# A tile's result placed directly behind the next tile's products, and one weight operation per step, in an expert layer with sorted tokens

### Which function is being tuned?

```python
logits = xt @ router_w.T
probs = softmax(logits); topk_w, topk_idx = top_k(probs, 2)
topk_w = topk_w / sum(topk_w)
comb = einsum('tk,tke->te', topk_w, one_hot(topk_idx, 8))
for e in range(8):
    gate = silu(xt @ Wg[e].T)
    up = xt @ Wu[e].T
    out = out + gate * up @ Wd[e].T * comb[:, e:e + 1]
x = x + gb * out
```

### What does the change do?

Nothing of the arithmetic changes, only order and waits:

- VectorE: `result(c-1)` stands behind `mult_pieces(c)` and `power_scale`, ahead of `low` and `lows(c)`; in the last step it stays at the end. The last instruction of a `power_scale` is no longer followed by a wait; it counts a new semaphore `powers_ok`, for which the next `power_scale` waits.
- The tables hold one high and one low per step, up to step 12 (two lows in steps 0 and 1), and squares behind `act_hi`. ALL_PREPARED goes from 11 to 14.
- GpSimd: in the loop the order is scatter j, `unscales(j+3)`, `slot_weights(j+2)`, gather j+4; the small products wait for `powers_ok`. At the start gather 0, three unscales, gathers 1 to 3, and two slot weights in place of three.
- The number of row buffers gets a name, ROWS_RING, and stays 4.

```diff
+ROWS_RING = 4
-ALL_PREPARED = 11
+ALL_PREPARED = 14
...
-        TILE_NORM = {1: [(4, W1_OF)], 3: [(4, W2_OF)], 4: [(5, W1_OF)], 6: [(5, W2_OF)], 7: [(6, W1_OF)], 9: [(6, W2_OF)],
-                     10: [(7, W1_OF)], 11: [(7, W2_OF)]}
-        TILE_HIGH = {1: [(4, 0)], 3: [(4, 2)], 4: [(5, 0)], 6: [(5, 2)], 7: [(6, 0)], 9: [(6, 2)], 10: [(7, 0)], 11: [(7, 2)]}
-        TILE_SQUARES = {0: [(4, 0)], 2: [(4, 2)], 5: [(5, 2)], 8: [(6, 2)]}
-        TILE_HIGH_END = {1: [(4, 1)], 4: [(5, 1)], 7: [(6, 1)], 10: [(7, 1)]}
-        TILE_SQUARES_END = {0: [(4, 1)], 2: [(5, 0)], 3: [(5, 1)], 5: [(6, 0)], 6: [(6, 1)], 8: [(7, 0)], 9: [(7, 1)], 10: [(7, 2)]}
-        TILE_LOW = {0: [(3, 1)], 1: [(3, 2)], 2: [(4, 1)], 5: [(5, 1)], 8: [(6, 1)], 11: [(7, 1)]}
-        TILE_LOW_END = {0: [(2, 2)], 1: [(4, 0)], 3: [(4, 2)], 4: [(5, 0)], 6: [(5, 2)], 7: [(6, 0)], 9: [(6, 2)], 10: [(7, 0)],
-                        11: [(7, 2)]}
+        TILE_NORM = {1: (4, W1_OF), 2: (4, W2_OF), 3: (5, W1_OF), 5: (5, W2_OF), 6: (6, W1_OF), 8: (6, W2_OF), 9: (7, W1_OF),
+                     11: (7, W2_OF)}
+        TILE_HIGH = {2: (4, 1), 3: (4, 2), 4: (5, 0), 5: (5, 1), 6: (5, 2), 7: (6, 0), 8: (6, 1), 9: (6, 2), 10: (7, 0), 11: (7, 1),
+                     12: (7, 2)}
+        TILE_SQUARES = {0: [(4, 0), (4, 1)], 1: [(4, 2)], 2: [(5, 0), (5, 1)], 3: [(5, 2)], 4: [(6, 0)], 5: [(6, 1)], 6: [(6, 2)],
+                        7: [(7, 0)], 8: [(7, 1)], 9: [(7, 2)]}
+        TILE_LOW = {**TILE_HIGH, 0: (3, 1), 1: (3, 2)}
...
-                for unit in at_tile(TILE_HIGH, c):
-                    high(*unit)
-                for unit in at_tile(TILE_SQUARES, c):
-                    squares(*unit)
+                if c in TILE_HIGH:
+                    high(*TILE_HIGH[c])
...
-                for unit in at_tile(TILE_HIGH_END, c):
-                    high(*unit)
-                for unit in at_tile(TILE_SQUARES_END, c):
+                if c == 1:
+                    high(4, 0)
+                for unit in TILE_SQUARES.get(c, []):
                     squares(*unit)
...
                 ve.wait_ge(s["norm_done"], NTH[e, of] + 1)
+                if NTH[e, of]:
+                    ve.wait_ge(s["powers_ok"], NTH[e, of])
...
             def tile_step(c):
                 mult_pieces(c)
-                for prep in at_tile(TILE_NORM, c):
-                    power_scale(*prep)
-                for unit in at_tile(TILE_LOW, c):
-                    low(*unit)
+                if c in TILE_NORM:
+                    power_scale(*TILE_NORM[c])
+                if c and not last(c):
+                    result(c - 1, (c - 1) % 2)
+                if c in TILE_LOW:
+                    low(*TILE_LOW[c])
                 lows(c)
                 if c == 0:
                     slot_weights()
-                for unit in at_tile(TILE_LOW_END, c):
-                    low(*unit)
-                if c:
+                    low(2, 2)
+                if c == 1:
+                    low(4, 0)
+                if last(c):
                     result(c - 1, (c - 1) % 2)
...
             def unscales(j):
                 e = po.value_load(tile_ei[0:1, j:j + 1], min_val=0, max_val=E - 1)
+                po.wait_ge(s["powers_ok"], NTH[place_by(j), W1_OF] + 1)
...
             def slot_weights(j, e):
+                po.wait_ge(s["powers_ok"], NTH[place_by(j), W2_OF] + 1)
...
-            for j in range(4):
-                gather(j)
+            gather(0)
             po.wait_ge(s["tile_ok"], 1)
             chosen = [unscales(j) for j in range(3)]
+            for j in range(1, ROWS_RING):
+                gather(j)
...
-                if j + 4 < SLOT_TILES:
-                    gather(j + 4)
                 if j + 3 < SLOT_TILES:
-                    slot_weights(j + 3, unscales(j + 3))
+                    chosen.append(unscales(j + 3))
+                if j + 2 < SLOT_TILES:
+                    slot_weights(j + 2, chosen[j + 2])
+                if j + ROWS_RING < SLOT_TILES:
+                    gather(j + ROWS_RING)
```

More of the change, by code:

```diff
@@ L340, in layer @@
             expo_ok sub_ok early_ok sel_ok sums_ok cnt_done tile_ok order_ok tokens_ok place_ok table_done source_ok dest_ok wt_ok wt_done weights_ok
-            sumsq_ok norm_done wscale_ok hi_ok lo_ok
+            sumsq_ok norm_done wscale_ok powers_ok hi_ok lo_ok
             gu_done sig_ok act_ok xt_done slot_ok slot_weight_ok unscale_ok act_hi_ok act_lo_ok down_done y_ok""".split()
@@ L345, in layer @@
         staged_in = [sem(f"staged_in{r}") for r in range(STAGED)]
-        xs_in = [sem(f"xs_in{r}") for r in range(4)]
+        xs_in = [sem(f"xs_in{r}") for r in range(ROWS_RING)]
         rows_out = [sem(f"rows_out{r}") for r in range(2)]
@@ L376, in turns @@
                 step(j)
-        def at_tile(table, c):
-            return table.get(c, [])
         def y_bank(c):
@@ L718, in turn_slots @@
             def turn_slots(c):
-                pe.wait_ge(xs_in[c % 4], 16 * (c // 4) + 16)
+                pe.wait_ge(xs_in[c % ROWS_RING], 16 * (c // ROWS_RING) + 16)
                 if c >= 1:
@@ L723, in turn_slots @@
                     pe.wait_ge(s["ident_ok"], 1)
-                rows16 = xs[c % 4][:, 0:D].bitcast(F16)
+                rows16 = xs[c % ROWS_RING][:, 0:D].bitcast(F16)
                 for k in range(4):
@@ L802, in tile_step @@
                     read_expert(c + 1)
-                for prep in at_tile(TILE_NORM, c):
-                    norm(*prep)
+                if c in TILE_NORM:
+                    norm(*TILE_NORM[c])
                 if c == 0:
@@ L1029, in power_scale @@
                     ve.tensor_tensor(up, up, w_product[:], ALU.mult)
-                    link(ve.reciprocal(w_scale[:, at + W_BACK:at + W_BACK + 1], w_product[:]))
+                    ve.reciprocal(w_scale[:, at + W_BACK:at + W_BACK + 1], w_product[:]).then_inc(s["powers_ok"], 1)
                 else:
@@ L1037, in power_scale @@
                     back = w_scale[:, at + W_BACK:at + W_BACK + 1]
-                    link(ve.tensor_tensor(back, back, w_scale[:, at + W_UNSCALE2:at + W_UNSCALE2 + 1], ALU.mult))
+                    ve.tensor_tensor(back, back, w_scale[:, at + W_UNSCALE2:at + W_UNSCALE2 + 1], ALU.mult).then_inc(s["powers_ok"], 1)
             def low(e, m):
@@ L1357, in result @@
                     ve.wait_ge(y_out[r], 16 * (c // 2))
-                ve.scalar_tensor_tensor(y_sb[r], y_bank(c)[:, 0:D], slot_weight[c % 4][:], xs[c % 4][:, GATE:GATE + D],
+                ve.scalar_tensor_tensor(y_sb[r], y_bank(c)[:, 0:D], slot_weight[c % 4][:], xs[c % ROWS_RING][:, GATE:GATE + D],
                                         ALU.mult, ALU.mult).then_inc(s["y_ok"], 1)
@@ L1454, in gather @@
             def gather(j):
-                po.indirect_dma_start(xs[j % 4], None, rows_d, bass.IndirectOffsetOnAxis(source_i[:, j:j + 1], 0),
-                                      bounds_check=last_token, oob_is_err=False).then_inc(xs_in[j % 4], 16)
+                r = j % ROWS_RING
+                po.indirect_dma_start(xs[r], None, rows_d, bass.IndirectOffsetOnAxis(source_i[:, j:j + 1], 0),
+                                      bounds_check=last_token, oob_is_err=False).then_inc(xs_in[r], 16)
             def unscales(j):
                 e = po.value_load(tile_ei[0:1, j:j + 1], min_val=0, max_val=E - 1)
+                po.wait_ge(s["powers_ok"], NTH[place_by(j), W1_OF] + 1)
                 po.tensor_tensor(unscale[j % 4][:], w_scale[:, bass.ds(e * W_COLS, 2)], common[:, G_UNSCALE:G_UP + 1],
@@ L1478, in _ @@
             po.wait_ge(s["source_ok"], 1)
-            for j in range(4):
-                gather(j)
+            gather(0)
             po.wait_ge(s["tile_ok"], 1)
             chosen = [unscales(j) for j in range(3)]
+            for j in range(1, ROWS_RING):
+                gather(j)
             po.wait_ge(s["dest_ok"], 1)
             po.wait_ge(s["weights_ok"], 1)
-            for j in range(3):
+            for j in range(2):
                 slot_weights(j, chosen[j])
```

### Where does the old version spend its time?

One profiled execution on the slowest core, in us unless ns is written; L12 is line 12 of the kernel. 1 busy time (PEld: TensorE's weight loads), 2 busy tenths in 40 slices (PEclk: granted clock), 3 DMA queues, 4 the chain that ended last, 5 costly groups with the idle time before them and its releaser, 6 DMA issues.

```text
span 269.9 us, 6531 instructions
## 1 busy us (share of the span) xinstructions
PE 225.5 (84%) x2380; PEld 189.0 (70%) x2380; DVE 179.5 (67%) x464; ACT 158.6 (59%) x281; POOL 113.9 (42%) x150
## 2 busy tenths in 40 slices
PE   7798989989661999848983999698888999999950
PEld 3526748679541379746982899498788999999940
DVE  1458489988989979973594549376974556545540
ACT  2315898979765556956591669558733544444420
POOL 1227829494100632181446045531466444455222
PEclk9599997979855589995999599779999999999995
DMA  7997346537431374592537164322334343333221
GB/s 244 346 408 286 98 130 235 184 116 257 156 118 39 94 278 136 209 271 61 166 119 192 36 168 132 68 49 51 58 62 72 63 78 70 79 61 61 25 36 19
DMA packets 15202, 35.96 MB, mean 133 GB/s; under 512 B 1920, under 2 KB 9472, under 8 KB 15172
## 3 DMA queue, kind: packets, MB, share of 16 engines
q1 hardware_dynamic: 8416, 24.00, 26.2%
q0 software_dynamic: 5152, 9.05, 17.2%
q10 hardware_dynamic: 1604, 2.51, 2.8%
HBM read 30.42 MB, written 6.17 MB: 136 GB/s over the span
## 4 chain that ended last, share of the span: by engine, by line
PE 33%; issue 22%; DMA 20%; DVE 9%; ACT 9%; POOL 3%; POOLq 2%; ACTq 1%; DVEq 0%
DMA out<-shared,dest_i 15%; PE bank L759 14%; PE bank L787 7%; PE bank L552 4%; ACT W L833 3%; DMA small<-in_small 3%; PE bank L541 3%; ACT W L840 2%; DMA x<-token_rows,source_i 1%; PE bank L630 1%; ACT W L846 1%; PE bank L507 1%; POOL rows L1456 1%; PE bank L726 1%; DVE W L1283 1%
## 5 line engine op out<-in xcount | busy, mean ns | idle before, releaser
L759 PE MATMUL bank<-x,W 128*128 128x128 f16 x1518 | 90.6, 221 | 1.5 <-DVE shared L1337 1.0
L759 PEld LDWEIGHTS bank<-x,W 128*128 x1518 | 88.9, 99 | 3.1 <-ACT x L968 1.8
L1492 POOL DMA_INDIRECT out<-shared,dest_i x23 | 36.5, 1586 | 84.3 <-DVE shared L1358 75.8
L974 ACT ACTIVATE x<-bank,unscale 128x256 f32<-128x256 f32 x69 | 30.8, 470 | 48.0 <-PE bank L759 41.4
L1337 DVE SCALAR_TENSOR_TENSOR shared<-bank,unscale,x 128x256 f32<-128x256 f32 (+1 forms) x92 | 36.7, 415 | 30.8 <-ACT x L974 29.9
L1044 DVE SCALAR_TENSOR_TENSOR W<-staged,w_scale_bits,W 128x1408 f16<-128x1408 f32 (+1 forms) x24 | 42.0, 1750 | 1.2 <-ACT W L840 0.7
L840 ACT ACTIVATE W<-staged,w_scale_bits 128x1408 f16<-128x1408 f32 (+1 forms) x24 | 36.0, 1499 | 6.9 <-DVE w_scale_bits L1025 4.5
L833 ACT ACTIVATE W<-staged 128x1408 bf16<-128x1408 f32 (+1 forms) x24 | 33.8, 1408 | 0.0
L787 PE MATMUL bank<-W,shared 128*128 x204 | 27.7, 296 | 1.6 <-issue 1.4
L787 PEld LDWEIGHTS bank<-W,shared 128*128 128x128 f16 x204 | 20.7, 105 | 6.2 <-issue 1.9
L787 PE MATMUL bank<-W,xn 128*128 x187 | 24.0, 285 | 1.3 <-DVE W L1044 1.2
(11 more groups left out here) (178 smaller groups left out, 314.0 us busy)
## 6 DMA issues: line engine op xcount, KB each, us to landing
staged<-in_w SPq DMA_DIRECT2D x16, 704.0 KB, 5.3
staged<-in_w SPq DMA_DIRECT2D x8, 768.0 KB, 4.3
x<-in_x SPq DMA_DIRECT2D x4, 256.0 KB, 9.4
W<-in_wmod SPq DMA_DIRECT2D x2, 512.0 KB, 8.9
token_rows<-mod_rows ACTq DMA_DIRECT2D x1, 1024.0 KB
out<-x SPq DMA_DIRECT2D x4, 256.0 KB, 3.7
token_rows<-rows SPq DMA_DIRECT2D x4, 256.0 KB, 2.3
W<-in_w_in ACTq DMA_DIRECT2D x1, 896.0 KB, 7.6
```

Of the source, the lines that this page charges most:

```text
L759: mm = pe.matmul(bank[2 + n][:, col:col + P], neurons(e, part, kc, of), half[:, kc * P:(kc + 1) * P], start=(k == 0), stop=(k == len(terms ...
L974: sc.activation(sig[:, n * PIECE:(n + 1) * PIECE], bank[2 + n][:, 0:PIECE], ACT.Silu, scale=unscale[c % 4][:, 0:1]).then_inc(s["sig_ok"], 1)
L1492: po.indirect_dma_start(out, bass.IndirectOffsetOnAxis(dest_i[:, j:j + 1], 0), y_sb[r], None, bounds_check=last_row, oob_is_err=True, comp ...
```

### How fast was the old version?

| what | us |
|---|---|
| median of 3 runs | 271.56 (271.39 to 273.45) |
| the profiled execution | 272.05 |
| its span, first to last instruction | 269.9 |
| TensorE, VectorE, ScalarE, GpSimd busy | 225.5, 179.5, 158.6, 113.9 |
| mean granted TensorE clock | 0.881 of full speed |

### What did the forecast say?

The tile loop was taken as the bound, with TensorE stopped by late gathered rows. Steps 1 to 13 fall from 104.3 to 80.3, 0.9 back for gathers: 23.1 off 272.05 gives 248.95, about 248.5 us; range 246.5 to 259.

### Did it help?

Faster: a run takes 6.7% less time than it did.

253.43 us, the median of 10 runs (251.27 to 255.09), against 272.34 for the kernel before in 10 runs; the ratio is 0.933, 95% interval 0.928 to 0.938. Ratios here are taken from the executions in the faster of two states alone, so they are not quite the quotient of the medians. The forecast was 248.5, range 246.5 to 259.0: faster, as forecast, inside the range, and 4.9 us short of the value. The profiled execution took 253.91, its span is 251.7 against 269.9, so 18.2 us went from the span. In the changed kernel L755 is gate/up, L783 down, L722 the turned rows, L485 the norm, L1354 the result, L1040 low, L1341 the first of lows, L1495 the scatter and L1456 the gather.

A forecast was written before the change was run, and what follows sets the result against it.

The forecast's parts named there:

- The bound and its cause: Tile loop: TensorE stops for gathered rows in steps 3, 6 and 9, since results come late; some 25 us lost.
- VectorE and ScalarE just below the floor: Tile steps: VectorE's 4.85 to 5.65 us and ScalarE's 5.74 stay under TensorE's 5.90 (6.13 with norm matmuls).
- The scatter held inside a low: GpSimd in the loop: a scatter starting inside VectorE's low is held; bounds 0 and 2.0 us, 2.0 taken.
- The sign set for it: Scatters of steps 2 to 12 would last 3 us or more on GpSimd; 1.6 would mean no hold.
- The gather in steps 4 to 9: Two-step loop from result through gather to next result but one, 8.3 + d: 0 to 3.9 us lost, 0.9 taken.
- the 0.9 us that I put aside: Allowance in the sum for late gathers over six steps of the tile loop.
- d: Landing of gathered rows, gather end to TensorE's start: 4.01, 4.99 and 2.38 us before; 3.65 taken as their middle.
- Step 3, put at 7.0: Third step of the tile loop: 12.89 us before, forecast 7.0, with 0.7 of waiting for squares at the norm.
- Rival (a): Tile loop: some gathers stay late and the clock falls, 5 to 7 us per such step; 254 to 262; chance 0.18.
- my main case: Whole kernel: between no wait at all and a landing of 4.99 us; 247 to 252, value 248.5, chance 0.62.
- (b): VectorE: the scatter holds up the low, not the reverse, some 0.8 us over the floor in ten steps; 256.5; chance 0.06.
- (c): VectorE reaches the result late anyway, waiting behind ScalarE's squares, so nothing moves; 270 to 272; chance 0.04.

The follow-up runs named there:

- e5: Changed kernel with the result moved ahead of the scales (power_scale) in the steps that have scales; ratio to the kernel before 0.922.
- e4: Changed kernel with six buffers for gathered rows in place of four; ratio to the kernel before 0.927, and 0.916 when run again.
- e7: Changed kernel, four buffers, with the result ahead of the scales and the gather directly behind the scatter; ratio to the kernel before 0.927.
- e6: Changed kernel with nine matmuls nobody reads, ahead of the turned rows in step 3; ratio to the kernel before 0.938.
- e1: Kernel before with only the result moved ahead of low and lows, old tables and GpSimd order kept; ratio to the kernel before 0.947.
- e3: Changed kernel with the gather directly behind the scatter again, ahead of the two small products; ratio to the kernel before 0.929.

### Why was the prediction right, and where it was not?

- *The bound and its cause.* Right: the stops for gathered rows, and behind them the late results. In the changed kernel the result starts 0.2 us behind gate/up from step 3 on, step 1 as worked out (108.69 for 108.45).
- *VectorE and ScalarE just below the floor.* Right; from step 4 on the result waits for TensorE, not the reverse, and steps 5 to 13 sum up to 54.7 us against 54.3.
- *The scatter held inside a low.* The hold is there and e5 showed it, but it is 1.3 us and not 2.0: scatter 0 took 2.95 in place of 1.6. The low and the first of lows lasted as in the sum; the rest of the scatter behind them, put at 1.4, took 0.9. The sign set for it, 3 us or more in steps 2 to 12, did not come: 1.58 to 2.90, the shorter ones where a scatter had waited for the one before and began late in the low or behind it. Those waits, 14.7 us in all, cost nothing, as I had it.
- *The gather in steps 4 to 9.* No stop at all; of the 0.9 us that I put aside nothing was used, which hides part of the miss in step 3. The three values of d that I had have 4.01 in their middle and a mean of 3.79, not 3.65; with 4.01 the step was 6.15 by my own sum, and no gather made a step that long.
- *Step 3, put at 7.0, is the term that failed.* It took 11.02, and step 4 behind it 7.06 in place of 5.9: 5.2 us, more than the whole error of the sum (4.4 in steps 1 to 13: 85.6 for 81.2; the loop's later start in this execution adds 0.5). I costed there only the norm's wait for squares, 0.7, and let the gather loop begin with step 4. By my own terms, result end, 2.3, 1.4, 0.7 and 1.06, gather 4 would have ended 5.5 us behind the result, and with a landing of 3.65 to 4.99 its rows would have come at 118.1 to 119.4 against TensorE's 118: no slack at all. Measured, it ended 6.0 behind the result: the scatter was 0.5 shorter than in that sum, but the small products, which met a second low that step 1 alone has, took 1.0 more. The landing took 5.31. Gather 4 on time (e4, e5, e7) puts steps 3 and 4 at 12.3 to 12.9, where I had 12.9.
- *The clock behind a stop.* Rival (a) put one such step at 5 to 7 us; it came true once, with 5.2, of which 2.9 are the clock (e6). The time, 253.43, fell between my main case (247 to 252) and this rival (254 to 262). But the length that I read off one row, over 2 us, is no rule: e1 stopped for 2.17 with its clock at 1.00 behind it, e3 for 1.65 and had down at 3.00.
- *Rivals (b), (c), (d)* did not occur: lows took 1.67 to 1.81, results came on time, no step but the third waited for rows. That the two halves of the change overlap, each worth 13.5 to 15.3 alone, I had not asked.

### What carries over to other kernels?

In a loop of several engines, follow the ring that comes back to the start (here result, scatter, gather, rows, down, result), and price it also for its first passage, where its slack is smallest and two extra operations of the preparation may lie in the way. Where one instruction is moved ahead, look at what the instruction that it releases on another engine will then run beside: 0.7 us of other work between the two removed the stop as two more buffers did. A stop of the matmul engine is to be priced with the clock that may fall behind it: 2.9 us here behind a wait of 2.35, 1.7 behind 1.65 in e3, nothing behind 2.17 in e1.

### What did the runs show of the hardware that was not expected?

A product of 128 by 1 or 2 on GpSimd, 0.2 us by itself, took 1.86 us when it met a low of VectorE. A scatter that began inside a low took up to 2.95 in place of 1.6, less the later it began (2.66 when 0.48 in, 2.19 when 0.94 in): in the changed kernel each of these ended 0.84 to 0.90 us behind the end of the first of lows, which follows the low. One that began ahead of the low took 1.6, and the low was none the longer in either case. The clock fell behind a stop of 1.65 us in one kernel and stayed up behind 2.17 in another; what decides it stays open.
